# Three VectorE operations of an FFN activation, written as scalar-and-tensor operations

**Profiler page.** One profiled execution on the slowest core, in us unless ns is written; L12 is line 12 of the kernel. 1 busy time (PEld: TensorE's weight loads), 2 busy tenths in 40 slices (PEclk: granted clock), 3 DMA queues, 4 the chain that ended last, 5 costly groups with the idle time before them and its releaser, 6 DMA issues.

```text
span 1180.8 us, 27065 instructions
## 1 busy us (share of the span) xinstructions
PE 1137.7 (96%) x7456; PEld 1015.9 (86%) x7456; DVE 1014.6 (86%) x2814; ACT 939.7 (80%) x3398; POOL 742.9 (63%) x938
## 2 busy tenths in 40 slices
PE   5689999999999999999999999999999999999997
PEld 4578898898888899999888899999988888988886
DVE  5899988878999977787899997888789999899984
ACT  5677888878888878977888887887788887788873
POOL 5788877767776645654666664665566665665641
PEclk9899999999999999999999999999999999999999
DMA  3763534534232142443322142243322212212111
GB/s 114 227 215 104 173 127 140 193 112 144 95 106 93 63 152 68 147 137 108 109 73 99 32 139 81 90 157 104 126 73 79 93 63 99 90 64 72 42 39 36
DMA packets 79361, 126.27 MB, mean 107 GB/s; under 512 B 5840, under 2 KB 49872, under 8 KB 74352
## 3 DMA queue, kind: packets, MB, share of 16 engines
q1 hardware_dynamic: 78176, 122.31, 31.8%
q10 hardware_dynamic: 816, 1.57, 0.4%
q0 software_dynamic: 224, 0.66, 0.2%
HBM read 87.82 MB, written 36.70 MB: 105 GB/s over the span
## 4 chain that ended last, share of the span: by engine, by line
PE 72%; DVE 18%; issue 5%; ACT 2%; DMA 1%; SPq 0%; DVEq 0%; POOL 0%; ACTq 0%
PE bank_t L677 9%; PE bank_q L546 5%; PE bank_o L548 5%; PE bank_o L546 5%; PE bank_o L547 5%; PE bank_q L548 5%; PE bank_q L547 5%; PE bank_s L546 4%; PE bank_s L548 4%; PE bank_s L547 4%; PE bank_y L714 4%; PE bank_y L716 4%; PE bank_y L715 4%; DVE probs L880 3%; PE bank_q L635 3%
## 5 line engine op out<-in xcount | busy, mean ns | idle before, releaser
L1456 POOL TENSOR_SCALAR probs<-probs,inv_sum 128x256 f32<-128x256 f32 (+3 forms) x512 | 288.0, 572 | 225.5 <-DVE inv_sum L889 225.5
L880 DVE CUSTOM_DVE_ANT_0 probs<-bank_s,maskf,q_scale 128x256 f32<-128x256 f32 (+3 forms) x512 | 277.2, 542 | 29.9 <-PE bank_s L659 28.9
L896 DVE TENSOR_TENSOR pT_lo<-bank_t,pT_hi 128x384 fp32r<-128x384 f32 (+2 forms) x512 | 231.1, 452 | 73.4 <-ACT pT_hi L1253 73.2
L1238 ACT ACTIVATE probs<-probs,exp_bias 128x256 f32<-128x256 f32 (+3 forms) x512 | 284.2, 559 | 5.9 <-DVE exp_bias L880 4.1
L1253 ACT ACTIVATE pT_hi<-bank_t 128x384 fp32r<-128x384 f32 (+2 forms) x512 | 208.7, 408 | 57.1 <-PE bank_t L677 57.0
L677 PE MATMUL bank_t<-idf,probs 128*128 128x128 f32 x1280 | 223.8, 273 | 4.2 <-POOL probs L1456 2.5
L1439 POOL TENSOR_TENSOR rope_a<-rope_a,rope_b 128x512 f32<-128x512 f32 x128 | 165.0, 1289 | 51.9 <-DVE rope_b L815 51.6
L1426 POOL TENSOR_TENSOR q_scale<-q_meansq,neg_half 128x4 f32<-128x4 f32 x128 | 131.3, 1026 | 65.2 <-DVE q_meansq L845 64.1
L714 PE MATMUL bank_y<-wo_sb,oT_hi 128*128 128x256 f32 x512 | 158.7, 310 | 4.0 <-DVE oT_lo L903 3.7
L677 PEld LDWEIGHTS bank_t<-idf,probs 128*128 128x128 f32 x1280 | 154.7, 141 | 7.4 <-issue 3.5
L546 PE MATMUL bank_s<-kt_ring,q_hi 128*128 128x256 f32 (+2 forms) x384 | 150.8, 393 | 1.2 <-DVE exp_bias L880 0.7
(11 more groups left out here) (212 smaller groups left out, 2918.8 us busy)
## 6 DMA issues: line engine op xcount, KB each, us to landing
wq_sb<-wq_split SPq DMA_DIRECT2D x24, 1024.0 KB, 5.2
wo_sb<-wo_split SPq DMA_DIRECT2D x96, 256.0 KB, 2.7
wq_split<-wq_sb SPq DMA_DIRECT2D x8, 1024.0 KB, 5.7
wo_split<-wo_sb SPq DMA_DIRECT2D x32, 256.0 KB, 2.2
kt_ring<-kt_split SPq DMA_DIRECT2D x15, 512.0 KB, 3.4
wkv<-wkv_split SPq DMA_DIRECT2D x6, 1024.0 KB, 5.7
v_cur<-v_split SPq DMA_DIRECT2D x15, 384.0 KB, 2.9
wo_raw<-in_wo SPq DMA_DIRECT2D x32, 128.0 KB, 2.4
```

The lines of the kernel that those rows point to most:

```text
L880: dve.tensor_tensor_reduce(probs[:, r, tri(i)], bank_s[i % 2][:, 0:w], maskf[:, S - w:S], scale=q_scale[:, q % 2, i, n % 4:n % 4 + 1], sca ...
L896: dve.tensor_tensor(p_blocks(pT_lo, r, i, w), bank_t[i % 2][:, 0:w * P].rearrange("p (j t) -> p j t", t=P), p_blocks(pT_hi, r, i, w).bitca ...
L1238: act.activation(p, p, ACT.Exp, bias=exp_bias[:, n % 2, i:i + 1], scale=-1.0, accum_out=row_sum[:, n % 2, i:i + 1]).then_inc(exp_done[i], 1)
L1456: pool.tensor_scalar(p, p, inv_sum[:, n % 2, i:i + 1], 1.0, ALU.mult, ALU.mult).then_inc(probs_ready[i], 1)
```

**Old kernel.**

| | before |
|---|---|
| time, median of 3 runs | 1183.39 us (1181.66 to 1183.73) |
| profiled execution, its own time | 1182.57 us |
| profiled execution, span | 1180.8 us |
| TensorE busy | 1137.7 us, 96% |
| VectorE busy | 1014.6 us, 86% |
| ScalarE busy | 939.7 us, 80% |
| GpSimd busy | 742.9 us, 63% |
| chain that ended last | TensorE 72%, VectorE 18% |

**Reference program.**

```python
x = L0_attn_hidden_states            # (4, 512, 256) f32
xn = _layernorm(x, axis=-1)
x = x + attention(xn, Wq, Wk, Wv, Wo, q_norm_w, k_norm_w) + ffn(xn, w_gating, w_linear)

def ffn(x, w_gating, w_linear):      # w_gating (2, 256, 1024), w_linear (1024, 256)
    ff_gate = qdot(x, w_gating[0])   # operands cast to float8_e4m3fn, result bf16
    gate_value = gelu(ff_gate)
    ff1 = qdot(x, w_gating[1])
    return qdot(gate_value * ff1, w_linear)
```

**Patch.** The product, the exponent mask and the last subtraction are issued as `scalar_tensor_tensor`, (in0 op0 scalar) op1 in1. The product and the subtraction first multiply by 1.0; the mask takes the same tile as both inputs.

```diff
                 elif part == 1:
                     dve.wait_ge(act_gelu, n + 1)
                     dve.wait_ge(slot_hi, highs[order["G", b, 2 * hc + 1] + 1])
-                    dve.tensor_tensor(act_b[:], act_b[:], up_b[:, n % 2], ALU.mult).then_inc(act_prod, 1)
+                    dve.scalar_tensor_tensor(act_b[:], act_b[:], 1.0, up_b[:, n % 2], ALU.mult, ALU.mult).then_inc(act_prod, 1)
                 else:
                     dve.wait_ge(act_prod, n + 1)
-                    dve.tensor_scalar(act_magic[:].bitcast(U16), act_b[:].bitcast(U16), 0x7F80, None, ALU.bitwise_and).then_inc(act_exp, 1)
+                    dve.scalar_tensor_tensor(act_magic[:].bitcast(U16), act_b[:].bitcast(U16), 0x7F80, act_b[:].bitcast(U16), ALU.bitwise_and,
+                                             ALU.bitwise_and).then_inc(act_exp, 1)
...
                     dve.wait_ge(act_sum, n + 1)
                     if hc == 0 and b > 0:
                         dve.wait_ge(slot_ready, order["D", b - 1, 1] + 1)
-                    dve.tensor_tensor(act8[:, hc], act_b[:], act_magic[:], ALU.subtract).then_inc(act_done, 1)
+                    dve.scalar_tensor_tensor(act8[:, hc], act_b[:], 1.0, act_magic[:], ALU.mult, ALU.subtract).then_inc(act_done, 1)
```

**Predicted.** Steps are mostly TensorE-bound, but 32 have their wait chain through VectorE's product and mask; 32 x 0.68 = 21.8 us, taken as 20 for gaps, gave 1203 us, between 1194 and 1213.

**Effect.** New time over old: 1.0167, so slower.

| | before | after |
|---|---|---|
| time, median | 1182.80 us (4 runs) | 1202.61 us (4 runs, 1201.99 to 1203.44) |
| ratio to before | | 1.0167, 95% interval 1.0155 to 1.0179 |
| profiled execution, its own time | 1182.57 us | 1201.99 us |
| profiled execution, span | 1180.8 us | 1200.2 us |
| TensorE busy | 1137.7 us | 1143.7 us |

The kernel is 19.8 us slower by the medians, 19.4 us by the spans of the two profiled executions. The clock granted to TensorE was 0.995 of full speed before and 0.996 after, so the clock has no part in it.

The account below looks back on a forecast made before the run.

Parts of the forecast that it names:

- What bounds the step: In each of the 32 product-and-mask steps, the chain passes through both VectorE instructions to q_lo, with no slack.
- The wait for GpSimd: Product and mask are slow from waiting for GpSimd, not arithmetic; behind it they need 0.29 and 0.15 us.
- The price of the new form: Product and mask: 0.68 us less 0.12 start-up, 0.56 behind GpSimd; 0.27 more for product, 0.41 for mask.
- The waits stay: GpSimd's following work moves back with product and mask, so their waits for GpSimd shouldn't shrink.
- The way to the other side: New form doesn't wait for GpSimd, runs in 0.68 us; two steps shrink by 0.41, about 1171 us; faster: chance 0.07.
- The sum: Product and mask growth over 32 steps: 32 x 0.68 = 21.8 us, taken as 20 because gaps may absorb part.
- The subtraction: Last subtraction grows by about 0.27 us but is off the chain, TensorE being late in its step; counted as nothing.

**Why the prediction was right.**

The main cause of the 19.8 us: written as a scalar-and-tensor operation, the product and the mask stream their 512 16-bit columns in about 0.55 us once GpSimd lets them run, where the plain product needed 0.29 and the plain mask 0.15. In most of the 32 steps this growth lies on the chain that runs through VectorE to q_lo, the low half of q, for which TensorE's next projection waits. With the mask alone changed the kernel was 11.2 us slower, with the product alone 7.6, with the last subtraction alone 1.0 (within its interval of nothing); these add up to 19.8. The forecast was 1203 us, and 1202.61 were measured.

Point by point:

- *What bounds the step.* It was said that in each of the 32 steps the chain passes through both instructions to q_lo, without slack. TensorE's idle time in front of the projections rose from 8.8 to 21.3 us, the largest change in its waits. But "each" went too far. After the change TensorE waits for q_lo in 23 of the 32 steps (the other 7 of its 30 listed waits come before the first product). From one product to the next the time grew by 0.62 to 0.71 us in 24 of the 31 gaps, but by 0.14 after the 9th (595.63 - 578.88 = 16.75 us before, 601.03 - 584.14 = 16.89 after), by 0.15 after the 11th and not at all after the 25th (34.82 us before, 34.81 after). In these three steps TensorE, not q_lo, is late: behind the 9th product the projection starts 0.25 us after the three transposes in front of it start, and 0.27 us after the change, with no wait in between, and behind the 25th 0.24 and 0.25 us. In four other gaps the growth was 0.47 to 0.92 us; what makes the difference there stays open.
- *The wait for GpSimd.* Both instructions were said to be slow because they wait for GpSimd. All but one of the 32 products took 0.86 or 0.87 us before, against a bare 0.42. Of the masks 26 took 1.07 us or more, two about 0.55, and four did not wait at all (0.28 or 0.29 us); these four grew by 0.40, about as much as the rest.
- *The price of the new form.* 0.56 us behind GpSimd was worked out from the old scalar-and-tensor line (0.68 us) less a start-up of 0.12; the trace shows 0.55 and 0.54. The growth was put at 0.27 us for the product and 0.41 for the mask, and measured at 0.269 and 0.418. In the last chunk, where the product hardly waits and the mask not at all, the product took 0.42 us before and 0.68 after and the mask 0.29 and 0.69: the same growth without the wait, so it is the rate that changed.
- *The waits stay.* It was argued that GpSimd's next work moves back too, so that the mask waits as long as before. With the product alone changed, the scaling behind it went from 0.76 to 1.02 us and the mask kept its wait (1.09 us in all). So the product's growth reaches the mask through GpSimd. The way to the other side, a new form that doesn't wait and takes a bare 0.68 us, did not happen: 1.13 and 1.50 us with the same wait in front.
- *The sum.* 32 x 0.68 = 21.8 us, cut to 20 for gaps. The means give 32 x (0.269 + 0.418) = 22.0 us, and the span grew by 19.4, with whatever the subtraction added. The size of the cut was a guess that came out well; it was not derived. A part of it can be named: the three gaps in which TensorE was late grew by 0.3 us together, where three usual ones grow by about 1.95.
- *The subtraction.* Counted as nothing because TensorE is the late one in its step: alone it cost 1.0 us, with an interval from 0.5 us faster to 1.8 us slower, although it grew by 0.267 us in each of 32.

The Trainium skill bears on the rate. "VectorE: DVE Perf Modes", in its section on the perf-mode tier table, gives bf16 operands in SBUF four elements per cycle as `tensor_scalar` and two as `tensor_tensor`. This case agrees, for its bf16 product and its uint16 mask: 0.15 us behind GpSimd with one input and 0.29 with two. The scalar-and-tensor form took 0.54, about half the rate of the plain operation with two inputs.

It bears on the wait as well. "SBUF — State Buffer", in the section "Who interferes with whom", says that a VectorE instruction with two SBUF inputs contends with a GpSimd instruction that reads SBUF, and that the order of issue decides which of two such instructions is blocked. The rows agree both ways: in the new form product and mask end 0.55 and 0.54 us after a GpSimd instruction ends, and GpSimd's 384-column scaling behind the product grew by 0.27 us, just what the product grew.

**What to carry to other kernels.**

Rewriting a plain 16-bit operation as a scalar-and-tensor operation that computes the same can halve its rate (0.29 us to 0.55) or quarter it (0.15 to 0.54); price it from a row that already has the new form, and count only the part behind the wait, since the wait in front stayed here. Where two engines hold each other up, growth on one moves the other's next work back, so a wait downstream doesn't swallow it. Then look which of the instructions lie on the chain, and in how many of their steps: of three that grew by 0.27 to 0.42 us, one cost nothing that can be told from zero.

**What the runs showed of the hardware beyond expectation.**

GpSimd paid for VectorE's slower form nearly one for one: the 128x384 scaling behind the product took 0.76 us before and 1.03 after, the 128x256 subtraction behind the mask 0.79 and 1.19, and where the 128x512 scaling stands behind the mask, as in most steps, 0.74 and 1.13, though none of these instructions was touched. GpSimd's busy time rose by 24.7 us, about as much as VectorE's (26.9 us), and yet that alone need not cost time: with the subtraction alone changed GpSimd was busy 5.9 us longer (748.8 us), and the kernel's time did not move clear of its interval.
